# Expert stage on one core: combine weights spread over the partitions by DMA through HBM, not by TensorE

### What is the reference?

```python
for _ in range(2):                                   # LOOPS
    x = rmsnorm(z, norm_w).reshape(T, D)             # T = 2048, D = 128
    combine = combine_weights(x, w_macro, w_micro)   # [T, 8], two experts of a token are not zero
    h = silu(einsum('td,efd->tef', x, w1))           # 8 experts, F = 256
    y = einsum('tef,edf->ted', h, w2)
    z = z + einsum('ted,te->td', y, combine)
```

### Which lines change?

The spreading product, `spread`, `cT16` with its high and low parts, and the bank they fill are left out. ScalarE copies the turned combine weights of a chunk (8 rows of 512, float32) into `cT32`. One DMA writes those rows to HBM, and when it has landed, eight DMAs, one for each expert, read a row back repeated over 128 partitions into one of two buffers of 8 x 512 float32 (16 KB a partition). VectorE multiplies by that buffer, in SBUF. One buffer lies over `w1` and `w2` in float32, the other over three tiles of the windowed attention, which are dead by then. A buffer is written again once all eight weightings of the chunk before the last are done.

```diff
@@ buffers @@
-        spread = sb("spread", [104, E1, P], F16)
+        cb1 = sb("cb1", [P, E1, CH])
+        kx = cb1[:, 0:4, :].rearrange("p (q w) (h k) -> p q w h k", q=2, h=NH)
...
+        sub = cb1[:, 4:6, :].rearrange("p q (h k) -> p q h k", h=NH)
+        pw = cb1[:, 6:8, :].rearrange("p q (h k) -> p q h k", h=NH)
...
+        w12 = sb("w12", [P, 2, E1 * F1])
+        w1, w2 = w12[:, 0, :], w12[:, 1, :]
...
-        cT16 = sb("cT16", [104, T], F16)
+        cT32 = wxT[0:E1, :]
+        cbw = [w12[:].rearrange("p n (a t) -> p (n a) t", t=CH), cb1[:]]
...
+        cw_spread = [[sem(f"e_cw_spread{slot}_{e}") for e in range(E1)] for slot in range(2)]
+        cw_dram = nc.dram_tensor("cw_rows", (2 * NC, E1, CH), F32).ap()
@@ SyncE, before the stores of the output @@
+            for q in range(2 * NC):
+                c = q % NC
+                sp.wait_ge(E["cw_moved"], q + 1)
+                sp.dma_start(cw_dram[q], cT32[:, c * CH:(c + 1) * CH]).then_inc(E["cw_stored"], 16)
+                sp.wait_ge(E["cw_stored"], 16 * (q + 1))
+                if q >= 2:
+                    sp.wait_ge(E["hid_w"], E1 * (q - 1))
+                for e in range(E1):
+                    sp.dma_start(cbw[q % 2][:, e, :], cw_dram[q, e].partition_broadcast(P))\
+                        .then_inc(cw_spread[q % 2][e], 16)
@@ TensorE @@
-            def spread_weights(u):
-
-                q, e = u // E1, u % E1
-                cs = slice(q % NC * CH, (q % NC + 1) * CH)
-                if e == 0:
-                    pe.wait_ge(E["c_lo"], q + 1)
-                need(pe, E["hid_w"], u)
-                mm(bankY[:], spread[:, e, :], cT16[:, cs], start=True, stop=True).then_inc(E["cb"], 1)
...
             first_product(1)
-            spread_weights(0)
             first_product(2)
-            spread_weights(1)
...
                     first_product(u + AHEAD)
-                if u + 2 < UNITS:
-                    spread_weights(u + 2)
@@ ScalarE @@
-            def weights_high(k, c):
+            def move_weights(k, c):
                 act.wait_ge(E["cw_turned"], NC * k + c + 1)
-                A(cT16[0:E1, c * CH:(c + 1) * CH], bankM[0:E1, :], ACT.Copy).then_inc(E["c_hi"], 1)
+                if k:
+                    act.wait_ge(E["hid_w"], E1 * (c + 1))
+                A(cT32[:, c * CH:(c + 1) * CH], bankM[0:E1, :], ACT.Copy).then_inc(E["cw_moved"], 1)
@@ VectorE @@
-            def weights_low(k, c):
-                cs = slice(c * CH, (c + 1) * CH)
-                dve.wait_ge(E["c_hi"], NC * k + c + 1)
-                if k == 0 and c == 0:
-                    dve.wait_ge(W["consts_b"], 2)
-                V.tensor_tensor(cT16[96:104, cs], bankM[0:E1, :], cT16[0:E1, cs], ALU.subtract)\
-                    .then_inc(E["c_lo"], 1)
...
             def weigh_hidden(u):
                 dve.wait_ge(E["act"], u + 1)
-                dve.wait_ge(E["cb"], u + 1)
+                dve.wait_ge(cw_spread[u // E1 % 2][u % E1], 16 * (u // (2 * E1) + 1))
                 h2 = hid[:, u % HB, :].rearrange("p (f t) -> p f t", f=2)
-                V.tensor_tensor(h2, bankY[:].unsqueeze(1).broadcast_to([P, 2, CH]), h2, ALU.mult)\
+                V.tensor_tensor(h2, cbw[u // E1 % 2][:, u % E1, :].unsqueeze(1).broadcast_to([P, 2, CH]), h2, ALU.mult)\
                     .then_inc(E["hid_w"], 1)
```

More of the change, by code:

```diff
@@ L230, in program @@
         qw = sb("qw", [P, 2, P])
-        kx = sb("kx", [P, 2, 2, NH, WIN])
+        cb1 = sb("cb1", [P, E1, CH])
+        kx = cb1[:, 0:4, :].rearrange("p (q w) (h k) -> p q w h k", q=2, h=NH)
         vw = sb("vw", [P, 2, 2, P])
         mx = sb("mx", [P, 2, NH])
-        sub = sb("sub", [P, 2, NH, WIN])
-        pw = sb("pw", [P, 2, NH, WIN])
+        sub = cb1[:, 4:6, :].rearrange("p q (h k) -> p q h k", h=NH)
+        pw = cb1[:, 6:8, :].rearrange("p q (h k) -> p q h k", h=NH)
         pT = sb("pT", [P, 2, NH // 2 * P])
         inv_w = sb("inv_w", [P, 2, P])
-        w1 = sb("w1", [P, E1 * F1])
-        w2 = sb("w2", [P, E1 * F1])
+        w12 = sb("w12", [P, 2, E1 * F1])
+        w1, w2 = w12[:, 0, :], w12[:, 1, :]
         w1h = sb("w1h", [P, 2, E1 * F1], F16)
@@ L267, in program @@
         E = {n: sem("e_" + n) for n in (
-            "xn", "xn_hi", "xn_lo", "logits", "exp_in", "exp_out", "weights_ready", "cw_turned", "c_hi", "c_lo", "pre", "act",
-            "hid_w", "hid_hi", "hid_lo_even", "hid_lo_odd", "y", "cb", "z")}
+            "xn", "xn_hi", "xn_lo", "logits", "exp_in", "exp_out", "weights_ready", "cw_turned", "cw_moved", "cw_stored",
+            "pre", "act", "hid_w", "hid_hi", "hid_lo_even", "hid_lo_odd", "y", "z")}
+        cw_spread = [[sem(f"e_cw_spread{slot}_{e}") for e in range(E1)] for slot in range(2)]
         x_final = sem("x_final")
@@ L391, in _ @@
             sp.wait_ge(S["x_updated"], NG)
-            sp.dma_start(w1[:], a["w1"]).then_inc(W["w12_loaded"], 16)
-            sp.dma_start(w2[:], a["w2"]).then_inc(W["w12_loaded"], 16)
+            sp.dma_start(w1, a["w1"]).then_inc(W["w12_loaded"], 16)
+            sp.dma_start(w2, a["w2"]).then_inc(W["w12_loaded"], 16)
+            for q in range(2 * NC):
[8 more added lines that the diff above has]
+                        .then_inc(cw_spread[q % 2][e], 16)
             for c in range(NC):
@@ L428, in _ @@
             pool.memset(head_of[:], 1.0).then_inc(W["pchain"], 1)
-            pool.memset(spread[:], 0.0).then_inc(W["pchain"], 1)
             pool.memset(wv_eo[:], 0.0).then_inc(W["pchain"], 1)
             pool.memset(ones_eo[:], 1.0).then_inc(W["pchain"], 1)
-            pool.wait_ge(W["pchain"], 5)
+            pool.wait_ge(W["pchain"], 4)
             pool.affine_select(out=earlier[:], in_=earlier[:], compare_op=ALU.is_ge, fill=0.0, base=-1,
@@ L437, in _ @@
                                pattern=[[-HD1, NH]], channel_multiplier=1).then_inc(W["pchain"], 1)
-            pool.affine_select(out=spread[:], in_=spread[:], compare_op=ALU.not_equal, fill=1.0, base=0,
-                               pattern=[[-1, E1], [0, P]], channel_multiplier=1).then_inc(W["pchain"], 1)
             pool.affine_select(out=ones_eo[:], in_=ones_eo[:], compare_op=ALU.is_ge, fill=0.0, base=0,
                                pattern=[[-WIN, 2], [0, HD1]], channel_multiplier=1).then_inc(W["pchain"], 1)
-            pool.wait_ge(W["pchain"], 9)
+            pool.wait_ge(W["pchain"], 7)
             pool.affine_select(out=head_of[:], in_=head_of[:], compare_op=ALU.is_ge, fill=0.0, base=HD1 - 1,
                                pattern=[[HD1, NH]], channel_multiplier=-1).then_inc(W["pchain"], 1)
-            pool.affine_select(out=spread[:], in_=spread[:], compare_op=ALU.not_equal, fill=1.0, base=-96,
-                               pattern=[[-1, E1], [0, P]], channel_multiplier=1).then_inc(W["pchain"], 1)
             pool.affine_select(out=ones_eo[:], in_=ones_eo[:], compare_op=ALU.is_ge, fill=0.0, base=WIN - 1,
@@ L504, in _ @@
             pool.memset(wx[:, :, 0:R0], 1.0).then_inc(W["consts_b"], 1)
-            pool.memset(cT16[0:96, :], 0.0).then_inc(W["consts_b"], 1)
             pool.wait_ge(N["h"], norm_count(2, "h", h2_count))
@@ L831, in _ @@
             norm(2, lambda e, c: e.wait_ge(W["x_ffn"], c + 1), True)
-            pe.wait_ge(W["pchain"], 14)
+            pe.wait_ge(W["pchain"], 11)
             mm(bank[0][:, 2 * P:2 * P + 1], owT[:], bqkv[:, 2:3], start=True, stop=True)\
@@ L920, in var @@
                 elif c % 2 == 0:
-                    pe.wait_ge(E["c_lo"], NC + c)
+                    pe.wait_ge(E["cw_moved"], NC + c)
                     to = bankM[:]
@@ L930, in logits @@
                 pe.wait_ge(E["xn"], NC * k + 2 * h + 2)
-                need(pe, E["c_lo"], NC * k + 2 * h)
+                need(pe, E["cw_moved"], NC * k + 2 * h)
                 for i in range(NT // 2):
@@ L939, in turn_weights @@
                 if c % 2:
-                    pe.wait_ge(E["c_lo"], NC * k + c)
+                    pe.wait_ge(E["cw_moved"], NC * k + c)
                 for i in range(4):
@@ L1170, in _ @@
             for dst, src in ((w1h, w1), (w2h, w2)):
-                A(dst[:, 0, :], src[:], ACT.Copy, scale=UP).then_inc(W["w_hi"], 1)
+                A(dst[:, 0, :], src, ACT.Copy, scale=UP).then_inc(W["w_hi"], 1)
             for c in range(NC):
@@ L1274, in _ @@
             inv_root(4, 3)
-            act.wait_ge(W["consts_b"], 2)
-            weights_high(0, 0)
-            weights_high(0, 1)
+            move_weights(0, 0)
+            move_weights(0, 1)
             def silu(u):
@@ L1302, in _ @@
                 if s in (11, 14):
-                    weights_high(k, 2 * h + s // 14)
+                    move_weights(k, 2 * h + s // 14)
                 if u - AHEAD - 1 in OUT_AT:
@@ L1527, in _ @@
             dve.wait_ge(W["exp_out"], 1)
-            dve.wait_ge(W["pchain"], 14)
+            dve.wait_ge(W["pchain"], 11)
             softmax_out(pr[:, :, 0:E0].unsqueeze(2), 1)
@@ L1555, in _ @@
```

(10 more changed lines are left out.)

### Where does the old version spend its time?

How to read it: one execution, slowest core, us unless ns; L and a number is a source line. 1 busy time by engine, 2 the same in 40 slices (tenths; PEclk the granted TensorE clock), 3 DMA queues, 4 the chain that set the end, 5 groups by cost and what they waited for, 6 DMA issues and landing times.

```text
span 743.3 us, 11274 instructions
## 1 busy us (share of the span) xinstructions
PE 646.6 (87%) x4210; PEld 258.6 (35%) x4210; DVE 451.3 (61%) x539; ACT 457.8 (62%) x803; POOL 354.2 (48%) x360
## 2 busy tenths in 40 slices
PE   8787889899999999998787699977989789799996
PEld 7344222222222222222244245532434333344442
DVE  2765566566675766630165668765596487568674
ACT  4652367576757675767363556665765876765773
POOL 4170367677686767687700367200342333233442
PEclk9995599999999999999988989986999999999999
DMA  8113025000000000000020000000000000000001
GB/s 198 43 43 86 1 54 118 1 2 2 1 2 1 2 1 1 2 1 1 1 114 0 0 2 0 1 0 1 0 1 0 1 1 0 1 0 1 15 14 29
DMA packets 12114, 13.84 MB, mean 19 GB/s; under 512 B 3504, under 2 KB 8224, under 8 KB 11680
## 3 DMA queue, kind: packets, MB, share of 16 engines
q1 hardware_dynamic: 12064, 13.18, 7.3%
HBM read 5.77 MB, written 1.05 MB: 9 GB/s over the span
## 4 chain that ended last, share of the span: by engine, by line
PE 57%; DVE 20%; ACT 11%; issue 7%; POOL 4%; POOLq 0%; ACTq 0%; DVEq 0%
PE stT L964 7%; PE bankY L729 7%; PE bank L713 7%; PE bank L988 7%; ACT probs L1116 5%; DVE part_max L1428 5%; PE bankM L746 4%; DVE hid L1720 3%; PE stT L680 3%; PE stT L857 3%; PE stT L684 2%; DVE hidh L1725 2%; POOL hidh L532 2%; DVE row_max L1435 1%; ACT hidh L1286 1%
## 5 line engine op out<-in xcount | busy, mean ns | idle before, releaser
L1428 DVE TENSOR_REDUCE part_max<-stT 128x4 f32<-128x2048 f32 (+2 forms) x80 | 147.8, 1864 | 89.5 <-PE stT L684 58.2
L532 POOL TENSOR_TENSOR hidh<-hid,hidh 128x1024 f16<-128x1024 f32 x32 | 76.1, 2378 | 185.6 <-ACT hidh L1286 185.6
L1116 ACT ACTIVATE probs<-bank 128x512 f32<-128x512 f32 (+2 forms) x256 | 112.1, 491 | 67.4 <-PE bank L713 64.5
L713 PE MATMUL bank<-q_st,lat 97*128 97x512 f16 (+3 forms) x384 | 108.0, 344 | 15.1 <-ACT probs L1116 7.7
L1720 DVE TENSOR_TENSOR hid<-bankY,hid 128x1024 f32<-128x1024 f32 x64 | 78.3, 1223 | 65.0 <-PE bankY L975 57.4
L988 PE MATMUL bank<-hidh,w2h 128*128 128x512 f16 x384 | 94.9, 383 | 19.2 <-DVE hidh L1725 10.5
L964 PE MATMUL stT<-xnh,w1h 128*128 128x512 f16 x384 | 95.1, 385 | 0.0
L1286 ACT ACTIVATE hidh<-hid 128x1024 f16<-128x1024 f32 x64 | 67.1, 1049 | 16.9 <-DVE hid L1720 16.4
L488 POOL TENSOR_TENSOR probs<-probs 128x768 f32<-128x768 f32 (+1 forms) x32 | 67.1, 2096 | 21.2 <-PE bankY L729 21.2
L1281 ACT ACTIVATE hid<-stT 128x1024 f32<-128x1024 f32 x64 | 65.1, 1016 | 18.3 <-PE stT L964 18.3
L713 PEld LDWEIGHTS bank<-q_st,lat 97*128 97x128 f16 x384 | 28.8, 98 | 120.6 <-ACT probs L1116 70.0
(11 more groups left out here) (294 smaller groups left out, 947.5 us busy)
## 6 DMA issues: line engine op xcount, KB each, us to landing
q_st<-xc SPq DMA_DIRECT2D x8, 256.0 KB, 5.2
w<-in_w SPq DMA_DIRECT2D x2, 1024.0 KB, 5.8
x_rows<-in_x SPq DMA_DIRECT2D x4, 256.0 KB, 3.4
q_st<-q_hi SPq DMA_DIRECT2D x16, 64.0 KB, 2.0
q_st<-q_hi SPq DMA_DIRECT2D x8, 128.0 KB, 2.5
q_st<-sq SPq DMA_DIRECT2D x4, 256.0 KB, 5.2
out<-x_rows SPq DMA_DIRECT2D x4, 256.0 KB, 2.3
wq_wo<-in_wqT SPq DMA_DIRECT2D x1, 512.0 KB, 6.8
```

The source lines that it names most:

```text
L532: pool.tensor_tensor(hidh[:, u % HH, 1, :], hid[:, u % HB, :], hidh[:, u % HH, 0, :], ALU.subtract)\
L713: mm(bank[e % 2][:, 0:CH - q0], lat[0:97, bq * L + kb * P:bq * L + (kb + 1) * P], q_st[0:97, GR * g + j, c * CH + q0:(c + 1) * CH], start= ...
L1116: A(probs_of(t)[:, j, 0:width], bank[e % 2][:, 0:width], ACT.Exp).then_inc(S["exp_done"], 1)
L1428: last = V.tensor_reduce(part_max[:, :, u:u + 1], heads_max[:, :, at:at + width], AX.X, ALU.max)
```

### How fast was the old version?

| | us |
|---|---|
| median of 3 runs | 745.3 (745.29 to 749.03) |
| profiled execution | 744.98, span 743.3 |
| granted TensorE clock, mean | 0.939 |
| TensorE matmuls busy | 646.6 (87%) |
| VectorE busy | 451.3 (61%) |
| ScalarE busy | 457.8 (62%) |
| GpSimd busy | 354.2 (48%) |

### What did the forecast say?

TensorE was taken to hold about half the expert stage's 233 us chain, the rest longer paths through VectorE, ScalarE and GpSimd. Sum: 745.3 - 9.1 - 1 - 4 + 1.5 = 732.7 us, 8 in 10 between 725.0 and 742.0.

### Faster or slower?

Change in run time: +0.89%.

| kernel | median us | lowest to highest | against before |
|---|---|---|---|
| before | 746.3 | 743.6 to 749.0 | |
| changed | 753.6 | 747.4 to 756.1 | 1.0089 (1.0071 to 1.0108) |

What follows compares the result with a forecast made beforehand.

Steps and rivals of the forecast that it cites:

- The multiply at full width stays on VectorE: Expert stage, weighting: VectorE keeps the full-width multiply; the forecast sum gave this no time.
- Leaving out the spreading products: Expert stage, TensorE: removing 64 spreading products, 3.9% of the 233 us chain, saves 9.1 us.
- the correction term: Expert stage, VectorE: dropping 8 small subtractions takes perhaps 1 us more off the chain.
- earlier weightings: Expert stage: weightings released by ScalarE alone start earlier, saving 4 of 18.7 us that weight loads waited for VectorE's low parts.
- The round trip through HBM: Combine weights to HBM and back: first broadcast there after 5.2 to 7.0 us, about in time; adds 1.5 us for all chunks.
- The strongest way to be slower: Expert stage: 64 broadcasts in succession at 4.3 us take 275 us against 233, about 787 us; chance of slower 0.08.

### Why was the prediction wrong?

The main cause: the weighting, a VectorE multiply, used to read the combine weights from PSUM and now reads both its operands from SBUF, and such a multiply and a GpSimd subtract on SBUF data can't run at the same time. Each waits until the other has ended. With that operand alone put back into PSUM and all transfers kept, the changed kernel took 737.4 us instead of 753.6; with that operand alone moved into SBUF in the kernel before, it took 762.4 instead of 747.2. With GpSimd's subtracts cut from 1024 to 64 columns, the kernel took 733.5 us with the operand in SBUF and 731.0 with it in PSUM, so without long subtracts beside it the SBUF operand costs 2.4 us and not 16.

- "The multiply at full width stays on VectorE": moving its operand from PSUM to SBUF was priced at nothing. This step failed. The 64 weightings grew from 78.3 to 113.3 us in total (60.8 from one buffer and 52.5 from the other), GpSimd's 32 subtracts from 76.1 to 81.1 us. About 16 of those 40 us reach the end of the kernel. The weighting stands on the chain from SiLU to the second product, and so does the subtract in every second unit.
- Leaving out the spreading products was forecast to give 9.1 us for their share of the chain, 1 us for the correction term, and 4 us for earlier weightings, 14.1 in all. With neither the transfers nor the SBUF operand the kernel took 0.9862 of the time before, 10.3 us less (7 to 14), close to the 10.1 without the term for earlier weightings. The runs do not split the total by term, but the waits fit a loss of the 4 us: TensorE's weight loads waited 15.8 us for VectorE's low parts instead of 18.7, but 19.8 for GpSimd's instead of 13.7, and VectorE's 57.4 us of waiting for the spreading product turned into 59.3 us of waiting for SiLU, which itself waits for the first product (27.1 us).
- The round trip through HBM was forecast at 1.5 us. With the operand in PSUM the transfers cost 1.2 us in the medians, with it in SBUF 3.3, neither resolved, and single executions at the same granted clock differ by less than 0.2 us (747.8 with and without, 737.3 with and without). The first broadcast was there in time: the first weighting began 4.8 us after the end of the copy, where 5.2 to 7.0 had been reckoned with. The 1.8 us in that sum was the time of an 8 KB transfer, while the store has 16 KB; the store and the issue of the first broadcast together took 1.5 us.
- The strongest way to be slower was given as transfers that can't keep up, 787 us. They kept up; the loss came in a way that the prediction does not name. With transfers left out and the operand left in SBUF the kernel still took 750.3 us.
- What could have been seen before: the trace of before has GpSimd's subtract at a mean of 2378 ns and a median of 2134. The long ones, up to 3165 ns, began beside VectorE's low part, which reads two SBUF tiles; weightings from PSUM ran straight through subtracts at 1.22 us.

The Trainium skill has this rule, in "SBUF — State Buffer", section "Who interferes with whom": a VectorE instruction with two SBUF inputs contends with a GpSimd instruction that reads SBUF, through a port that they share under an exclusive lock. The traces agree: a weighting of 1.22 us took 3.15 beside a subtract, and ended 1.08 us after it. The same section of the Trainium skill says that a DMA never contends with a compute engine; the runs agree as far as they resolve it, with 0.9862 of the time before both with the transfers and without them when the operand was in PSUM.

The granted clock of TensorE over the stage is the last thing that moved. Mean granted clock is the number before the DMA share in these lines, for the stretch from 512 us to the end, of before, after, and after with the operand in PSUM:

```profile
512.00:743.30 231.30, 203.30 (x931) 90.23 (x929) 152.65 (x215) 158.46 (x171) 76.08 (x32) 0.98 0.02 5
```

```profile
512.00:753.50 241.50, 202.44 (x869) 89.53 (x868) 179.35 (x208) 156.33 (x172) 81.11 (x32) 0.92 0.23 75
```

```profile
512.00:735.60 223.60, 192.31 (x864) 86.35 (x862) 148.19 (x208) 155.83 (x171) 72.78 (x32) 0.96 0.25 81
```

The clock of the stage was 0.98, 0.92 and 0.96. The lower level (1.2 instead of 2.4 GHz) makes the products dearer. A stretch of the changed kernel with a mean granted clock of 0.60, and two groups of six matmuls (start us, us) from it:

```profile
592.00:602.00 10.00, 10.00 (x36) 5.92 (x37) 4.86 (x9) 3.73 (x5) 2.57 (x1) 0.60 0.00 0
```

```profile
595.42 2.72 PE L972 MATMUL stT<-xnh,w1h 128*128 128x512 f16 x6
...
600.29 1.46 PE L972 MATMUL stT<-xnh,w1h 128*128 128x512 f16 x6
```

The same six matmuls took 2.72 us there and 1.46 us a little later, and over the stage the 768 matmuls of the two products were busy for 199.6 us instead of 190.0. Why the clock fell is not shown. That TensorE had more idle time does not explain it by itself: from 512 us to the end it was idle for 39.1 us in the changed kernel and for 38.8 us in the kernel before with its operand in SBUF, which kept 0.98. Single executions of the changed kernel went from 747.4 us at a mean clock over the span of 0.933 to 756.1 us at 0.919.

Most of the loss doesn't need the clock. Without transfers, the profiled executions took 747.8 us with the operand in SBUF and 735.1 us with it in PSUM, 12.7 us apart at mean clocks over the span of 0.936 and 0.937. With transfers, executions at 0.936 and 0.937 took 747.8 and 735.1 us too. So, as an estimate from these single executions, about 13 of the 16 us are the two engines taking turns, and the other 3 go with the lower clock.

### What carries over to other kernels?

When a change moves an operand of a VectorE instruction from PSUM to SBUF, ask what GpSimd does meanwhile: with two SBUF inputs on one side and a GpSimd instruction that reads SBUF on the other, the two engines take turns. Here that cost 16 us, more than the 10 us that leaving out the 64 matmuls saved. It is seen in the maximum of a group against its median, and in a pair of overlapping instructions of which one ends a fixed time after the other. Time saved on TensorE is only kept if the instruction that took over the data is as free to run as before.

### What did the runs show of the hardware?

- A weighting of 1024 columns with both inputs in SBUF that began inside GpSimd's subtract ended 1.07 to 1.09 us after it, whatever part of the subtract was left: 21 weightings of the changed kernel that the trace shows singly, and all 24 of the kernel before with its operand in SBUF. The profile shows the wait as busy time of VectorE. With one input in PSUM such a weighting took 1.21 to 1.23 us.
- Even short work is held until the other's instruction ends: a GpSimd subtract of 64 columns that began inside a weighting took 1.27 us, and 0.31 alone. A VectorE multiply of 32 columns with two SBUF inputs, 0.19 us alone, took 2.13 us when it began beside a subtract (541.42, with GpSimd's from 541.38 to 543.51) in the changed kernel.
- Eight broadcasts of one 2 KB row to 128 partitions (256 KB each) took SyncE 3.65 us to issue and landed after 5.0 us (median) into one buffer and 5.5 into the other, beside 5.2 us for the kernel's other 256 KB transfers into `q_st`.
